# A low-rank mixture layer: up factors in two loads, the second down round behind the first up product

## What was changed

The up factors of the two rounds come in loads of their own. The load with wi and the first two tokens now also carries the down factors of round 0 instead of round 1, and those of round 1 come in a further load behind it. The down product of expert 0 goes to the first low bank instead of the first up bank, so that up 0 waits for no copy of a down product, while down round 0 waits for the copy of expert 4's up product. Down round 1 moves from ahead of up 0 to behind it.

```diff
--- before.py
+++ after.py
@@ -21,10 +21,10 @@
 FROM_PSUM = 4
 HALF = F // 2
 NEXT = F + FIRST * S + (F + D)
-COPIES_BEFORE_UP = (1, 2, 3)
-
-
-def build(nc, xt_1, xt_2, x_0, x_1, ids, up_0, up_1_down_0, wi_rows_down, wo_t, out):
+COPIES_BEFORE_UP = (0, 2, 3)
+
+
+def build(nc, xt_1, xt_2, x_0, x_1, ids, up_0, up_1, wi_rows_down, down_1, wo_t, out):
     F32, I32 = mybir.dt.float32, mybir.dt.int32
     ALU, ACT = mybir.AluOpType, mybir.ActivationFunctionType
 
@@ -46,19 +46,18 @@
         wo_sb = sb("wo_sb", [128, CH, D])
 
 
-        up0_sb = sb("up0_sb", [128, D + F])
-
-        mixed_sb = sb("mixed_sb", [128, 2 * (D + F)])
+        upf_sb = sb("upf_sb", [128, ROUNDS, D + F])
+        down1_sb = sb("down1_sb", [128, F + D])
 
         next_sb = sb("next_sb", [128, NEXT])
         wi_sb = next_sb[:, 0:F]
         xt_first = next_sb[:, F:F + FIRST * S].rearrange("p (j t) -> p j t", j=FIRST)
 
         def upf(r):
-            return mixed_sb[:, 0:D + F] if r else up0_sb[:, :]
+            return upf_sb[:, r, :]
 
         def downf(r):
-            return next_sb[:, F + FIRST * S:NEXT] if r else mixed_sb[:, D + F:]
+            return down1_sb[:, :] if r else next_sb[:, F + FIRST * S:NEXT]
 
         def xt(j):
             return xt_first[:, j, :] if j < FIRST else xt_rest[:, j - FIRST, :]
@@ -74,7 +73,7 @@
         up_ps = [bank(f"up_ps{k}") for k in range(SLOTS)]
         wi_ps = bank("wi_ps")
 
-        ids_in, next_in, wo_in = sem("ids_in"), sem("next_in"), sem("wo_in")
+        ids_in, next_in, down1_in, wo_in = sem("ids_in"), sem("next_in"), sem("down1_in"), sem("wo_in")
         upf_in = [sem(f"upf_in{r}") for r in range(ROUNDS)]
         xt_in = [sem(f"xt_in{k}") for k in range(2)]
         x_in = [sem(f"x_in{k}") for k in range(2)]
@@ -82,6 +81,7 @@
         w1_product, w2_product = sem("w1_product"), [sem(f"w2_product{r}") for r in range(ROUNDS)]
         up_product, down_product = sem("up_product"), sem("down_product")
         w1_copied, half_copied = [sem(f"w1_copied{r}") for r in range(ROUNDS)], sem("half_copied")
+        low0_copied = sem("low0_copied")
         row_w1_made, hidden_made = sem("row_w1_made"), sem("hidden_made")
         w2_copied, w2_merged = sem("w2_copied"), sem("w2_merged")
         wi_copied = sem("wi_copied")
@@ -90,16 +90,21 @@
 
 
 
+
         def table_bank(e):
             return (up_ps + [wi_ps] + low_ps)[e]
 
+        def down_table_bank(e):
+            return table_bank(e) if e else low_ps[0]
+
         block = ctx.enter_context(nc.Block())
 
         @block.sync
         def _(sp):
-            sp.dma_start(up0_sb[:, :], up_0).then_inc(upf_in[0], 16)
-            sp.dma_start(mixed_sb[:, :], up_1_down_0).then_inc(upf_in[1], 16)
+            sp.dma_start(upf(0), up_0).then_inc(upf_in[0], 16)
+            sp.dma_start(upf(1), up_1).then_inc(upf_in[1], 16)
             sp.dma_start(next_sb[:, :], wi_rows_down).then_inc(next_in, 16)
+            sp.dma_start(downf(1), down_1).then_inc(down1_in, 16)
             sp.dma_start(xt_rest[:, 0:EARLY - FIRST, :], xt_1).then_inc(xt_in[0], 16)
             sp.dma_start(wo_sb[:, :, :], wo_t).then_inc(wo_in, 16)
             sp.dma_start(xt_rest[:, EARLY - FIRST:, :], xt_2).then_inc(xt_in[1], 16)
@@ -133,7 +138,8 @@
 
             for e in (0, 2, 4, 6):
                 act.wait_ge(w1_product, e + 1)
-                act.activation(w1[:, e, :], table_bank(e)[:, :], ACT.Copy).then_inc(w1_copied[e // TILES], 1)
+                act.activation(w1[:, e, :], table_bank(e)[:, :], ACT.Copy)\
+                    .then_inc(low0_copied if e == TILES else w1_copied[e // TILES], 1)
 
             act.wait_ge(half_copied, 1)
             act.activation(w1[:, 7, HALF:F], table_bank(7)[:, HALF:F], ACT.Copy)\
@@ -141,7 +147,7 @@
 
             def copy_w2(e):
                 act.wait_ge(w2_product[e // TILES], e % TILES + 1)
-                act.activation(w2_raw[:, e, :], table_bank(e)[:, :], ACT.Copy, scale=ALPHA).then_inc(w2_copied, 1)
+                act.activation(w2_raw[:, e, :], down_table_bank(e)[:, :], ACT.Copy, scale=ALPHA).then_inc(w2_copied, 1)
 
             def relu(j):
                 act.wait_ge(up_product, j + 1)
@@ -179,7 +185,8 @@
                         in1=wi_sb[:, cols] if j < FROM_PSUM else wi_ps[:, :], op0=ALU.mult, op1=ALU.add)
 
                     if j == 0:
-                        merge.wait_op(w1_copied[1], TILES, "sem-ge")
+
+                        merge.wait_op(w1_copied[1], TILES - 1, "sem-ge")
                     elif j >= SLOT_SEEN:
 
                         merge.wait_op(hidden_made, j - SLOTS + 1, "sem-ge")
@@ -246,7 +253,7 @@
                 for c in range(CH):
                     for i in range(TILES):
                         tile = slice(i * TILE_ROWS, (i + 1) * TILE_ROWS)
-                        product = pe.matmul(table_bank(r * TILES + i)[:, c * D:(c + 1) * D],
+                        product = pe.matmul(down_table_bank(r * TILES + i)[:, c * D:(c + 1) * D],
                                             downf(r)[tile, c * 128:(c + 1) * 128], downf(r)[tile, F:F + D],
                                             start=True, stop=True)
                         if c == CH - 1:
@@ -256,7 +263,9 @@
 
                 pe.wait_ge(row_w1_made, j + 2 if j else 1)
                 if j < SLOTS:
-                    pe.wait_ge(w2_copied, COPIES_BEFORE_UP[j])
+
+                    if j > 0:
+                        pe.wait_ge(w2_copied, COPIES_BEFORE_UP[j])
                 elif j < SLOT_SEEN:
                     pe.wait_ge(hidden_made, j - SLOTS + 1)
                 for c in range(CH):
@@ -280,18 +289,22 @@
                     experts.append(load_expert(j + PE_LOADED_AHEAD))
 
 
-
             pe.wait_ge(w1_copied[0], TILES)
+            pe.wait_ge(low0_copied, 1)
+            pe.wait_ge(next_in, 16)
             w2_products(0)
-            pe.wait_ge(next_in, 16)
-            pe.wait_ge(w1_copied[1], TILES)
-            w2_products(1)
             experts = []
             for j in range(EARLY):
                 if j == FIRST:
                     pe.wait_ge(xt_in[0], 16)
                     pe.wait_ge(ids_in, 16)
                 up(j)
+                if j == 0:
+
+
+                    pe.wait_ge(down1_in, 16)
+                    pe.wait_ge(w2_copied, 1)
+                    w2_products(1)
                 if PE_LOADED_FROM <= j < PE_LOADED_FROM + PE_LOADED_AHEAD:
                     experts.append(load_expert(j - PE_LOADED_FROM))
 
@@ -339,8 +352,9 @@
         "x_1": lay(x[X_HALF:B].transpose(1, 0, 2)),
         "ids": lay(np.asarray(itok_B_0_7).reshape(1, B)),
         "up_0": lay(up_factors[0]),
-        "up_1_down_0": lay(np.concatenate([up_factors[1], down_factors[0]], 1)),
-        "wi_rows_down": lay(np.concatenate([*wi_and_rows, down_factors[1]], 1)),
+        "up_1": lay(up_factors[1]),
+        "wi_rows_down": lay(np.concatenate([*wi_and_rows, down_factors[0]], 1)),
+        "down_1": lay(down_factors[1]),
         "wo_t": lay(np.asarray(L0_cond_wo).T.reshape(CH, 128, D).transpose(1, 0, 2)),
     }
     nc = bacc.Bacc("TRN2", target_bir_lowering=False, num_devices=1)
```

## The program it belongs to

```python
x = hidden_states                                   # [32, 128, 128]
hidden_i  = einsum('bsd,fd->bsf', x, wi)
hidden_i += 2 * einsum('bsr,fr->bsf', einsum('bsd,rd->bsr', x, common_wi_a), common_wi_b)
hidden_i += expert_lora(x, expert_ids, experts_wi_a, experts_wi_b)
hidden_i  = relu(hidden_i)
hidden_o  = einsum('bsf,df->bsd', hidden_i, wo)
hidden_o += 2 * einsum('bsr,dr->bsd', einsum('bsf,rf->bsr', hidden_i, common_wo_a), common_wo_b)
hidden_o += expert_lora(hidden_i, expert_ids, experts_wo_a, experts_wo_b)
return x + hidden_o
# expert_lora(x, ids, Wa, Wb): 2 * (x @ Wa[ids].T) @ Wb[ids].T for each token
```

## The kernel as it stood

| What | Value |
|---|---|
| time, median of 3 runs | 71.17 us (70.7 to 71.49) |
| time of the profiled execution | 70.94 us |
| span of the profiled execution | 69.2 us |
| PE busy | 64.7 us (94%), 599 matmuls |
| VectorE, ScalarE, GpSimd busy | 30.2, 26.8, 10.1 us |
| granted TensorE clock | 1.00 in every stretch looked at |
| DMA from 5 to 16 us | 415 to 433 GB/s |
| up factors of round 0, 320 KB | 3.2 us from issue to landing |
| up factors of round 1 with down factors of round 0, 640 KB | 4.4 us from issue to landing, issued at 1.17 us |
| wi, two tokens and down factors of round 1, 704 KB | 5.6 us from issue to landing, issued at 1.65 us |

### One profiled run, no edit

One profiled execution on the slowest core, in us unless ns is written; L12 is line 12 of the kernel. 1 busy time (PEld: TensorE's weight loads), 2 busy tenths in 40 slices (PEclk: granted clock), 3 DMA queues, 4 the chain that ended last, 5 costly groups with the idle time before them and its releaser, 6 DMA issues.

```text
span 69.2 us, 1753 instructions
## 1 busy us (share of the span) xinstructions
PE 64.7 (94%) x599; PEld 60.8 (88%) x599; DVE 30.2 (44%) x54; ACT 26.8 (39%) x47; POOL 10.1 (15%) x12
## 2 busy tenths in 40 slices
PE   5987699999999999999999999999999999999960
PEld 2214599999999999999999999999999999999950
DVE  0007888776877571550541523514505505202230
ACT  2406999888866662303303303203113023033000
POOL 1000004999993000000000000000000000000000
DMA  0899999996000000202202012022022022021031
GB/s 0 261 383 435 423 421 432 412 436 284 14 0 9 0 0 0 76 0 76 81 5 76 24 52 76 9 76 76 0 76 76 0 81 78 2 81 44 32 111 41
DMA packets 3609, 8.23 MB, mean 119 GB/s; under 512 B 402, under 2 KB 2578, under 8 KB 3346
## 3 DMA queue, kind: packets, MB, share of 16 engines
q1 hardware_dynamic: 3600, 8.13, 30.5%
q10 hardware_dynamic: 2, 0.00, 0.0%
HBM read 6.03 MB, written 2.10 MB: 118 GB/s over the span
## 4 chain that ended last, share of the span: by engine, by line
PE 86%; DMA 6%; ACT 2%; SPq 1%; issue 0%; DVE 0%
PE up_ps L265 42%; PE low_ps L275 40%; DMA mixed_sb<-up_down 6%; PE low_ps L241 2%; PE low_ps L249 2%; ACT w L136 2%; PE up_ps L275 1%; SPq L100 1%; DVE out_sb L222 0%; ACT w L139 0%
## 5 line engine op out<-in xcount | busy, mean ns | idle before, releaser
L148 ACT ACTIVATE hidden<-up_ps 128x512 f32<-128x512 f32 x32 | 19.1, 597 | 32.5 <-PE up_ps L265 32.5
L275 PE MATMUL low_ps<-w,hidden 128*128 x248 | 30.1, 275 | 0.0
L265 PE MATMUL up_ps<-xt_rest,row_w 128*128 128x128 f32 x240 | 29.3, 275 | 0.0
L275 PEld LDWEIGHTS low_ps<-w,hidden 128*128 128x128 f32 x248 | 28.9, 192 | 0.0
L265 PEld LDWEIGHTS up_ps<-xt_rest,row_w 128*128 128x128 f32 x240 | 28.0, 192 | 0.0
L176 DVE SCALAR_TENSOR_TENSOR row_w<-w,wi_ps 128x512 f32<-128x512 f32 x28 | 19.1, 684 | 3.9 <-PE up_ps L265 2.5
L196 DVE TENSOR_TENSOR out_sb<-low_ps,x_sb 128x256 f32<-128x256 f32 x15 | 6.4, 425 | 25.9 <-PE low_ps L275 25.9
L127 POOL TENSOR_TENSOR w<-w_raw,wo_sb 128x512 f32<-128x512 f32 x8 | 9.9, 1269 | 11.0 <-DVE row_w L176 11.0
L232 PE MATMUL low_ps<-const-bfloat16-1.0 128*128 128x512 bf16 x7 | 3.0, 600 | 0.8 <-PEq L346 0.8
L176 DVE SCALAR_TENSOR_TENSOR row_w<-w,next_sb 128x512 f32<-128x512 f32 (+1 forms) x5 | 2.8, 584 | 0.5 <-ACT w L139 0.2
L169 DVE COPY w<-up_ps 128x512 f32<-128x512 f32 x1 | 0.7, 692 | 5.1 <-PE wi_ps L241 5.1
(11 more groups left out here) (22 smaller groups left out, 14.4 us busy)
## 6 DMA issues: line engine op xcount, KB each, us to landing
x_sb<-x SPq DMA_DIRECT2D x2, 1024.0 KB, 13.6
xt_rest<-xt SPq DMA_DIRECT2D x2, 960.0 KB, 8.5
out<-out_sb SPq DMA_DIRECT2D x15, 128.0 KB, 1.7
next_sb<-wi_rows_down SPq DMA_DIRECT2D x1, 704.0 KB, 5.6
mixed_sb<-up_down SPq DMA_DIRECT2D x1, 640.0 KB, 4.4
up_sb<-up SPq DMA_DIRECT2D x1, 320.0 KB, 3.2
wo_sb<-wo_t SPq DMA_DIRECT2D x1, 256.0 KB, 7.6
out<-out_sb SPq DMA_DIRECT2D x2, 64.0 KB, 1.5
```

Of the source, the lines that this page charges most:

```text
L148: act.activation(hidden[:, j, :, :].rearrange("p c t -> p (c t)"), up_ps[j % SLOTS][:, :], ACT.Relu).then_inc(hidden_made, 1)
L265: product = pe.matmul(up_ps[j % SLOTS][:, c * S:(c + 1) * S], row_w1[:, j % SLOTS, c * 128:(c + 1) * 128], xt(j), start=True, stop=True)
L275: product = pe.matmul(into, hidden[:, j, c, :], w2[:, bass.ds(experts[j], 1), c, :].rearrange("p e d -> p (e d)"), start=(c == 0), stop=(c ...
```

## Forecast, written ahead of the run

PE was taken to bound the kernel; about 0.4 us gained at the copies was eaten by the exposed half merge, net 0 to 0.1 us. Forecast 71.1 us, 8 times in 10 between 70.6 and 71.6.

## On the chip

The edit cost 1.6% of the run time.

The changed kernel takes 72.12 us (median of 6 runs, 71.73 to 72.63) against 70.98 us before (70.70 to 71.60, 6 runs). The ratio is 1.0164, with a 95% interval of 1.0127 to 1.0200: slower by 1.1 us, where 71.1 us was forecast. The profiled execution took 71.73 us, with a span of 70.0 us.

What follows compares the result with a forecast made beforehand.

Steps and rivals of the forecast that it cites:

- That PE's start sets the end: PE runs nearly without a gap from 9.45 us; the change saves only what it takes off that work's start.
- That the copies of the up products end near 7.7 us instead of 8.13: On ScalarE: earlier up factors for round 1 remove its wait between the rounds, a gain of about 0.4 us.
- That the load with wi lands near 6.5 us: Down round 0 waits for this load, which has 320 KB fewer ahead and should land near 6.5 us.
- That the first down round ends near 8.0 us and is just off the path: On PE: down round 0 waits for the load with wi, then takes 1.17 us of matmuls, ending near 8.0 us.
- That the bare half merge eats the gain of the copies: Before up 0: exposed half merge of about 0.43 us plus hand-offs; up 0 near 8.25 us, net 0 to 0.1 us.
- That PE's work behind it stays the same: Behind up 0, the second down round and the other ups are the same work, which began at 8.27 us before.
- The way to the other side that the prediction named, 71.9 us,: Load with wi at 7.25 us, 0.1 to 0.2 us per matmul switch: 0.8 us more; slower by over 1%: 0.08.

## Afterwards

### Why the prediction was wrong

It forecast 71.1 us, no change; measured were 72.12 us against 70.98. Two causes stand behind the 1.14 us, each shown alone. Splitting a load in two made the load with wi land late in seven of eight traces: the split alone, in the old kernel, made it land at 8.43 instead of 7.28 us in its trace and cost 0.62 us (71.57 against 70.95 us, ratio 1.0098). And moving the second down round behind up 0, the first up product, costs time even with the old loads: the new order and bank alone cost 0.73 us (71.69 against 70.96 us, ratio 1.0088). The two add up to 1.35 us; the intervals of the ratios are too wide to say that together they cost less. That the time of the changed kernel moves with the load, its two profiled executions show: from one to the other the load landed 0.95 us later (8.59 against 7.64), up 0 started 0.94 us later, and the execution took 0.95 us more, though the copies of the up products ended at nearly the same time (7.76 and 7.86).

- **That PE's start sets the end: right.** Up 2 started 0.80 us later in the profiled execution (12.07 instead of 11.27), and the span grew by 0.8 us.
- **That the copies of the up products end near 7.7 us instead of 8.13: right in kind.** They ended at 7.86 in the changed kernel, and at 7.31 with the split alone, where the first pass of round 0's up products took 0.71 us instead of 1.13. So 0.3 to 0.8 us was there to be gained, had nothing else waited.
- **That the load with wi lands near 6.5 us: the step that failed first.** It was worked out from the 320 KB that no longer stand ahead of it. A load is moved in 16 parts, and a wait for it ends with the last. Of this load 14 parts were there by 6.32 us; the last two came at 7.62 and 7.64. Eight traces hold kernels with one load more; in seven of them the last part comes between 7.64 and 8.75 us, while in the two with the old loads it comes at 7.28 and 7.27. With the old loads no packet of this load took over 356 ns; with one load more, the longest took 586 to 1,595 ns where 215 is the median. The longest packet alone does not tell how late the load is: with 638 ns it was once on time (6.31 us), and with 586 ns its last part came 2.5 us behind its 8th. The Trainium skill, "DMA: Bandwidth & Descriptors", section "Two DMAs through the same engine are not ordered", says that nothing orders loads across the 16 engines. The trace agrees: a part of the load of round 1's down factors landed at 6.62 us, a microsecond ahead of the last part of the load with wi, issued before it.
- **That the first down round ends near 8.0 us and is just off the path: wrong by that load.** It started at 7.78 us, behind the load, and up 0 started when it was done (8.88), not behind the half merge (the merge of token 0's first 256 columns, done near 8.3). The forecast's own terms, 6.5 and 1.17 us, make 7.7 and not 8.0; the wait for expert 4's copy, which ended near 7.0 in the changed kernel, is not among them. With the new order and the old loads the step held, though narrowly: the half merge held up 0, the first down round would have let it start only about 0.1 us sooner.
- **That the bare half merge eats the gain of the copies: right, and the order's cost.** With the new order and the old loads up 0 started 0.60 us behind the last copy, where PE's work had started 0.14 us behind it. The forecast set this loss of about 0.5 us against the gain of 0.4 us; with the old loads there is no gain to set it against, and it stands bare in the time.
- **That PE's work behind it stays the same: missed by a small term.** Two further changes between four-tile matmuls (four side by side, 32 rows each) and full ones made the same matmuls take 3.19 instead of 3.00 us, 0.1 us for each.
- **The way to the other side that the prediction named, 71.9 us,** was the right one: the load landing at its old 7.25 us, and the changes of PE's mode. It was put at too low a chance (0.08 for slower by over 1%), and the load was later still. Its terms come to 0.5 to 0.7 us, a little under the 0.8 us that it gave.

What stays open: why a further 320 KB load makes another load late. Holding back the loads behind it is no cure (the load with wi landed once at 6.31 and once at 8.57 us), and the small load right behind it is not needed for it (moved away: 8.45 us). How the 1.14 us divides in the changed kernel is not settled either: with the later loads held back and the load on time in the trace, the kernel took 71.75 us, but its copies were late then.

### What to carry to other kernels

A load that PE waits for lands with its slowest part: bytes over rate gave here when most of it was there, not when the wait ended, so look at the landing of every part before work is moved behind an earlier landing. Splitting a load to get one half sooner was not free for the load behind it; measure the split alone. Work that fills a wait should be moved behind another step only when that step's own input (here the half merge) is ready by then.

### What the runs showed of the hardware

PE's full clock (2.4 GHz, the upper of its two levels) comes at another time in each execution, though PE's work up to 3.8 us is the same. Where the trace has a record of it, it begins at these times, and the first pass of round 0's up products (three of its matmuls) takes:

```
kernel                                      full clock from, us   first pass, us
new order, loads of before                  3.51                  0.71
new loads, order of before                  3.64                  0.70
changed, small load moved back              4.81                  1.16
changed                                     4.83                  1.13
changed, first down round not waiting       6.22                  1.23
changed, later loads held back              6.28                  1.23
new loads, order of before, loads held back 6.52                  1.23
```

Before that moment PE had started the seven warm-up matmuls and, in the late cases, up products too. The other three traces have no record; their first pass takes 0.70 us in the kernel before, 0.71 with the split alone and 1.11 in the second execution of the changed kernel. So all five traces of kernels with both the new loads and the new order have the late clock, and of the other five only one has; whether the change has to do with that is not shown. In the changed kernel's first profiled execution it held up nothing on the way to up 0, as the half merge was done near 8.3 us, ahead of the down round that had waited for the load. The granted clock of 1.00 that the profile prints for a stretch does not show any of this: it reads 1.00 from 3 to 4.5 us in the changed kernel too.

The copies end at 7.3 us in the two traces with the split loads, an early clock and the old order, and at 8.4 with the clock at 6.22 or 6.28 us: a late clock hides what an earlier load could bring. The Trainium skill, "TensorE: Matmul & The Clock Gate", Part 1, says that the moment of the change to full clock varies by about 500 ns to either side from run to run. The seven traces here, one execution each, spread more widely, over 3.0 us from 3.51 to 6.52.

A part that falls behind stays behind. In the second execution of the changed kernel one part of the load with wi came 2.5 us behind the middle of its load, and in each of the six loads issued after it one part came 2.1 to 2.4 us behind. With the small load moved back, two parts came 2.3 and 2.4 us behind, and two or more of each later load by 2.0 us or more. So in these executions the delay arose once and was not made up.

With one load more and none held back, SyncE's issue of the second load into xt_rest took 0.81 to 1.88 us instead of 0.47. It is the seventh load then; the seventh of the kernel before took 0.50 us to issue.
